# The second layer's last product turned, and the joint to the third layer rearranged

## The chip, the cores and the metric

One core of a Trainium2 chip runs the whole program. The metric is the device time of one execution in microseconds (us), the median of several runs.

## The reference, cut to what matters

Four graph layers follow one another, each with a residual and a layer norm over the 128 features. There are 8 graphs of 1024 nodes, x is (8, 1024, 128), and all share one 0/1 adjacency of 1024 x 1024.

```python
# layer 0: attention of h = x W + b_lin with itself, masked by adj; + b
# layer 1 (the "second layer"), S = adj, so that weighting = adj * adj
def _slconv(x, adj, S, W):
    support = jnp.einsum('bnf,fh->bnh', x, W)
    weighting = adj * S
    return jnp.einsum('nm,bmh->bnh', weighting, support)
h = relu(_slconv(x, adj, S, W1)); h = relu(_slconv(h, adj, S, W2)); return _slconv(h, adj, S, W3)
# layer 2 (the "third layer"): A_hat = (adj + I) scaled by the roots of the degrees
agg = jnp.einsum('nm,bmd->bnd', A_hat, features)
# then Linear(128 -> 256), batch norm, relu, Linear(256 -> 128), batch norm
# layer 3: attention with 4 heads, masked by adj
x = _layernorm(x + layer(x, ...), axis=-1)       # after each of the four
```

## The kernel before, in words

Every layer is a block in which the five engines run their own instruction streams and meet through semaphores; between two blocks all engines wait for each other. x of all graphs stays in SBUF (`keep.x_all`), the negated adjacency in bf16 (`keep.neg_a`), and its transpose in 32-bit form in `keep.a2t`, 8 tiles of 128 x 1024. Values that go through a fast 32-bit product (fp32r) are split into a high and a low part, and each product is done with both; plain fp32 products and transposes take longer per column.

**First layer, start.** SP issues the loads: x of graph 0, W, `bl` (b_lin), `bo` (b, spread over 128 partitions), eight blocks of the adjacency, the other graphs. `bl` and `bo` count on one semaphore, `bl_in`, and ACT waits for both before its first copy of a transposed x (`prepare`, L515), GpSimd too. `bl` is used by ACT at L517 only, `bo` by GpSimd at L583. DVE first negates three adjacency blocks (L626) and then does the low parts `hT_lo` (L618). PE: transposes of x (L420), the projection (L426), transposes of hT (L422), scores (L445).

**Second layer.** Four trips of two graphs (g = 0, 1). A list of jobs (`Order`) gives each a PSUM bank in turn and says which engine empties it. `over_nodes` (L831) fills a bank of 128 x 512 with 16 products of 512 columns: 8 node tiles, weights from the high and then the low part, moving operand a slice of `a2t`. A trip: `y1`, 2 banks a graph (x, in the second half of `n_hi` and `n_lo`); `h1` (L869), 48 products of 256 columns in all; `y2`, 4 banks a graph; `h2` (L841), `s3` (L853, fp32); then `z`, 2 banks a graph, over `n_hi`/`n_lo`. `z` comes out with features on partitions, so ACT copies it to `zt`, PE transposes it back (job `o`, L897, 16 transposes a trip), and DVE adds x and takes statistics (L1086, L92, L96) in four groups of 4 node tiles; GpSimd makes the terms (L143 to L148) and ACT normalises (L155).

**The joint.** Behind the last trip PE transposes the adjacency again (L906, 8 times 8 bf16 transposes, into 4 banks of PSUM), ACT (six) and DVE (two) copy it over `a2t` (L929, L1045), with the last trip's norms between them, GpSimd adds the identity to each diagonal block (L984), PE transposes the third layer's weights (L912, L914), and DVE copies and splits them (L1105, L1106, L719, L721).

**Third layer.** PE aggregates graph 0 (L1179, 32 products of 512 columns on `a2t`, weights `x_hi`, `x_lo`; graph 1 and every second one use `x_hi1`, `x_lo1` in the slab), then waits for `spread`, makes the degree products (L1187), aggregates graph 1, and so on. DVE first scales graph 1 (L1267), splits it (L1270, L1272) and fills `spread` (L1275). GpSimd turns the adjacency into penalties for the last layer (L1163).

**Addresses.** They follow from the order and the sizes of the allocations, in bytes of a partition. Low end: `x_all` at 16,512, ident at 65,664, `n_hi` of graph 0 at 68,288 (also the slab's start), its `n_lo` at 76,480, L0 `e_s` at 149,472; second layer: `w1_hi` 95,136, `w2_hi` 97,184, `n_hi`, `n_lo` of graph 1 at 107,424 and 115,616, `f_hi` of graph 0 at 123,808. High end: `a2t` 196,576, `x_hi` 186,240; `x_hi1` 142,016; L3 `e_s` 133,824. Tiles advance by 512 bytes or multiples. Their remainders by 512:

| tile | remainder by 512 |
|---|---|
| `a2t` (moving in `y1`, `y2`, `z`, aggregates) | 480 |
| `n_hi`, `n_lo` of graph 0; `x_hi1`, `x_lo1` | 192 |
| `n_hi`, `n_lo` of graph 1 | 416 |
| `x_hi`, `x_lo` | 384 |
| `f_*` and `w1_*`, `w2_*` of the second layer | 416 |
| L0 `e_s`; L3 `e_s` | 480; 192 |

Of the kernel before, what the change touches and what calls it, by code (L numbers as in the profile page):

```python
# [42 lines left out]
class Mem:  # L43
# [270 lines left out]
def layer0(nc, x, adj, W, b_lin, b_out, keep):  # L314
# [14 lines left out]
    with ExitStack() as ctx:  # L329
# [27 lines left out]
            "x_in0", "x_in1", "x_in", "bl_in", "zeroed", "ident_done", "neg_done", "w_in", "passed", "x_cur", "xb_done", "x_ps", "x_left",  # L357
# [29 lines left out]
        def _(sp):  # L387
# [6 lines left out]
            sp.dma_start(bl[:], b_lin.rearrange("(p o) -> p o", o=1)).then_inc(s["bl_in"], 16)  # L394
            sp.dma_start(bo[:], b_out.rearrange("(o c) -> o c", o=1).broadcast_to([P, C])).then_inc(s["bl_in"], 16)
# [7 lines left out]
        def _(pe):  # L403
            def prepare(b, par, j):
# [100 lines left out]
        def _(act):  # L505
            def prepare(b, par, j):
# [9 lines left out]
                elif kind == 1:  # L516
                    nc.scalar.activation(hT[:, part], bank, ACT.Identity, bias=bl[:]).then_inc(s["hT_done"], 1)  # L517
# [35 lines left out]
            act.wait_ge(s["bl_in"], 32)  # L553
# [5 lines left out]
        def _(pool):  # L559
# [7 lines left out]
            pool.wait_ge(s["bl_in"], 32)  # L567
# [44 lines left out]
        def _(dve):  # L612
# [80 lines left out]
class Order:  # L693
# [3 lines left out]
    def __init__(self, jobs):  # L697
        self.jobs = jobs
        self.index = {j: n for n, (j, _) in enumerate(jobs)}
        self.trip = {"p": len(jobs), "a": sum("a" in e for _, e in jobs), "d": sum("d" in e for _, e in jobs)}  # L700
# [4 lines left out]
    def count(self, who, job):  # L705

        n = self.index[job] + 1
        return n if who == "p" else sum(who in e for _, e in self.jobs[:n])
# [15 lines left out]
def layer1(nc, W1, W2, W3, after, l2, keep):  # L724
# [29 lines left out]
    with ExitStack() as ctx:  # L754
        m = Mem(nc, ctx, "l1")
        zt = m.sb("zt", [P, G, HALVES, BANK])
        zt_flat = zt[:].rearrange("p g n c -> p (g n c)")
        w2_f, w1_f, xs = zt_flat[:, 0:B1 * H2], zt_flat[:, B1 * H2:B1 * H2 + H1], zt_flat[:, 0:BC]
# [4 lines left out]
        n_hi, n_lo = [keep.n_hi, m.sb("n_hi1", [P, NT * H1], F32R)], [keep.n_lo, m.sb("n_lo1", [P, NT * H1], F32R)]  # L763
# [18 lines left out]
        p_w = bank(("o", 0, 0))  # L782

        def turned(mt):

            return ps[mt % 4][:].bitcast(BF16)

        @block.sync
        def _(sp):
# [4 lines left out]
            sp.dma_start(l2.w1_in[:], n1.rearrange("(k p) d -> p k d", p=P)).then_inc(s["next_in"], 16)  # L794
            sp.dma_start(l2.w2_in[:], n2).then_inc(s["next_in"], 16)
# [9 lines left out]
        def _(pe):  # L805
            pe.wait_ge(act_out, ap)
            pe.wait_ge(dve_out, dp)
            with pe.Fori(0, NB // G) as r:
# [47 lines left out]

                for g in range(G):
# [29 lines left out]
                for g in range(G):  # L887
                    emptied(("s3", g, HALVES - 1))
                    for n in range(HALVES):
                        over_nodes(("z", g, n), g, 0, n)  # L890
                for g in range(G):
                    for n in range(HALVES):
                        job = ("o", g, n)
# [1010 lines left out]
```

## Time and profile before

| | us |
|---|---|
| median of 3 runs (lowest to highest) | 1457.15 (1456.96 to 1460.64) |
| the profiled execution, its own time | 1457.73 |
| its span | 1455.9 |
| PE busy | 1404.2 (96%) |
| DVE busy | 1029.7 (71%) |
| ACT busy | 877.6 (60%) |
| GpSimd busy | 310.7 (21%) |

PE is TensorE's matmul, PEld its weight load, DVE VectorE, ACT ScalarE, POOL GpSimd, SP the queue that issues DMAs. A line such as L831 is a line of the kernel. Matmuls are pipelined and overlap in the profile, so a stage's cost per product is its length over its products. A trip of the second layer takes about 103 us; the first runs from 316.33 us to 419.25, the last from 625.07 to 728.05.

### The profile page before, as it was taken

The numbers are of one execution on the slowest core, as the hardware profiler recorded it, in microseconds if no ns is written. First come the engines' busy times: TensorE is split into PE (matmuls) and PEld (weight loads), VectorE is DVE, ScalarE is ACT, GpSimd is POOL, SyncE is SP. The second block draws the span as 40 slices with busy tenths as digits, with TensorE's granted clock in tenths as the row PEclk, the third lists the DMA queues.
The fourth block names the chain that finished last, engine by engine and source line by source line (L and its number), as shares of the span: only waits on it lengthen the run. The fifth ranks groups of instructions, "written<-read, shape, count | busy, mean of one in ns | idle before, by whom it ended". The sixth has DMA issues, their size and how long they took to land. (4 is left out here: it accounts for less than half of the span.)

```text
span 1455.9 us, 27370 instructions
## 1 busy us (share of the span) xinstructions
PE 1404.2 (96%) x9876; PEld 1104.5 (76%) x9876; DVE 1029.7 (71%) x2044; ACT 877.6 (60%) x1568; POOL 310.7 (21%) x524
## 2 busy tenths in 40 slices
PE   6999999999999999999979878999999999999997
PEld 4899999988888888888868646666666666666665
DVE  5988888863332342252278687898989999999896
ACT  3666666662132141141143566898989898989896
POOL 2234333430010010020082014022221212121112
PEclk9999999999999999999999998999999999999999
DMA  7000000010000000000000005434251515152510
GB/s 235 1 1 1 0 0 0 0 40 0 1 1 0 0 0 0 0 0 0 0 1 1 0 0 116 120 67 135 55 150 41 153 38 152 38 152 59 140 32 16
DMA packets 39679, 63.59 MB, mean 44 GB/s; under 512 B 4896, under 2 KB 22688, under 8 KB 39584
## 3 DMA queue, kind: packets, MB, share of 16 engines
q1 hardware_dynamic: 39072, 61.29, 16.1%
q0 software_dynamic: 512, 1.05, 0.4%
q8 instruction: 57, 0.93, 0.3%
q14 instruction: 38, 0.31, 0.1%
HBM read 39.26 MB, written 18.87 MB: 40 GB/s over the span
## 5 line engine op out<-in xcount | busy, mean ns | idle before, releaser
L1772 DVE CUSTOM_DVE_ANT_0 l_e_s<-l_pS,keep_neg_a 128x1024 f32<-128x1024 f32 x256 | 311.4, 1217 | 19.0 <-PE l_pS L1619 18.8
L1707 ACT ACTIVATE l_e_s<-l_e_s,l_rmin 128x1024 f32<-128x1024 f32 x256 | 296.3, 1158 | 11.8 <-DVE l_rmin L1772 9.7
L1602 PEld LDWEIGHTS l_pE<-keep_ident,l_e_s 128*128 128x128 f32 x2048 | 222.1, 141 | 92.5 <-issue 80.4
L1602 PE MATMUL l_pE<-keep_ident,l_e_s 128*128 128x128 f32 x2048 | 280.7, 279 | 2.6 <-ACT l_et L1715 1.5
L1619 PE MATMUL l_pS<-l_k,l_q 128*128 128x512 f32 x512 | 191.9, 456 | 5.2 <-DMA l_q<-l_lo_s 5.2
L1715 ACT COPY l_et<-l_pE 128x512 f32<-128x512 f32 x256 | 148.8, 581 | 31.0 <-PE l_pE L1602 29.2
L1781 DVE COPY l_et<-l_pE 128x512 f32<-128x512 f32 x192 | 131.9, 687 | 17.1 <-PE l_pE L1602 17.0
L525 ACT ACTIVATE l_e_s<-l_e_s,l_rmin 128x1024 f32<-128x1024 f32 x64 | 73.8, 1153 | 113.2 <-DVE l_rmin L647 113.2
L1633 PE MATMUL l_pV<-l_et,l_v_n 128*32 128x256 f32 x2048 | 136.4, 385 | 0.0
L461 PEld LDWEIGHTS l_pV<-l_h_n,l_et 128*128 128x128 f32 x992 | 119.3, 191 | 7.3 <-DVE first_y L661 1.9
L461 PE MATMUL l_pV<-l_h_n,l_et 128*128 128x128 f32 x992 | 121.6, 276 | 0.3 <-DVE first_y L661 0.2
L1052 DVE TENSOR_TENSOR l_f_lo<-l_ps,l_f_hi 128x512 fp32r<-128x512 f32 x48 | 32.5, 690 | 112.9 <-ACT l_f_hi L934 112.9
L831 PE MATMUL l_ps<-graph_a2t,first_n_hi 128*128 128x512 f32 x256 | 101.6, 397 | 1.0 <-DVEq L1093 1.0
L831 PE MATMUL l_ps<-graph_a2t,first_n_lo 128*128 128x512 f32 x256 | 101.2, 395 | 0.0
L1633 PEld LDWEIGHTS l_pV<-l_et,l_v_n 128*32 128x32 f32 x2048 | 53.7, 109 | 61.8 <-issue 37.8
L831 PE MATMUL l_ps<-graph_a2t,l_n_lo 128*128 128x512 f32 x256 | 100.6, 393 | 0.0
L831 PE MATMUL l_ps<-graph_a2t,l_n_hi 128*128 128x512 f32 x256 | 100.6, 393 | 0.0
L1619 PEld LDWEIGHTS l_pS<-l_k,l_q 128*128 128x128 f32 x512 | 80.0, 192 | 19.5 <-issue 14.0
L109 POOL TENSOR_TENSOR l_ln_ve<-l_ln_mv,l_ln_consts 128x2 f32<-128x2 f32 x32 | 6.2, 195 | 412.3 <-DVE l_ln_mv L96 412.3
L635 DVE TENSOR_TENSOR l_t_s<-l_pS,keep_neg_a 128x1024 f32<-128x1024 f32 x64 | 77.8, 1216 | 22.3 <-PE l_pS L445 21.8
L934 ACT ACTIVATE l_f_hi<-l_ps 128x512 fp32r<-128x512 f32 x48 | 27.8, 595 | 107.1 <-PE l_ps L831 106.9
L143 POOL TENSOR_TENSOR l_ln_ve<-l_ln_mv,l_ln_consts 128x4 f32<-128x4 f32 x16 | 3.2, 200 | 387.3 <-DVE l_ln_mv L96 387.1
(259 smaller groups left out, 2775.6 us busy)
## 6 DMA issues: line engine op xcount, KB each, us to landing
l_k<-k_stage SPq DMA_DIRECT2D x28, 512.0 KB, 8.5
l_q<-q_stage SPq DMA_DIRECT2D x56, 256.0 KB, 5.2
keep_x_all<-in_x SPq DMA_DIRECT2D x8, 512.0 KB, 7.1
l_a_f<-in_adj SPq DMA_DIRECT2D x8, 512.0 KB, 10.5
out_x<-l_y SPq DMA_DIRECT2D x32, 128.0 KB, 1.9
k_stage<-l_hi_s SPq DMA_DIRECT2D x7, 512.0 KB, 2.7
k_stage<-l_lo_s SPq DMA_DIRECT2D x7, 512.0 KB, 3.6
q_stage<-l_hi_s SPq DMA_DIRECT2D x7, 512.0 KB, 2.7
```

Source lines behind the costliest of these rows:

```text
L461: last = nc.tensor.matmul(sums(b, ib)[:, i2, :], et[ib % 2][:, j, i2 * P:(i2 + 1) * P], h_n[par][:, j, :], start=j == 0, stop=j == NT - 1)
L525: nc.scalar.activation(e_s[:, st % 4, :], e_s[:, st % 4, :], ACT.Exp, bias=rmin[:, st:st + 1], scale=-1.0, accum_out=rsum[:, st:st + 1]).t ...
L635: nc.vector.tensor_tensor(t_s[:, st % 4, :], pS[st % 2][:].rearrange("p a b -> p (a b)"), keep.neg_a[:, st, :], ALU.mult).then_inc(s["t_do ...
L831: last = nc.tensor.matmul(bank(job)[:], v[:, at:at + P], keep.a2t[:, t, n * BANK:(n + 1) * BANK], start=t == 0 and k == 0, stop=t == NT - ...
L1052: nc.vector.tensor_tensor(dst, bank(job)[:], as_f32(hi), ALU.subtract).then_inc(dve_out, 1)
L1602: last = nc.tensor.transpose(pE[k][:, j * P:(j + 1) * P], e_s[:, st % 4, (4 * k + j) * P:(4 * k + j + 1) * P], keep.ident[:])
L1619: last = nc.tensor.matmul(pS[st % 2][:, k, :], q4[:, h, at:at + P], k4[par][:, h, k * BANK:(k + 1) * BANK], start=True, stop=True)
L1633: last = nc.tensor.matmul(pV[h * HD:(h + 1) * HD, 0:PW], v_n[par][:, j, h * HD:(h + 1) * HD], et[ib % 2][:, h, j, :], start=j == 0, stop=j ...
L1707: nc.scalar.activation(e_s[:, st % 4, :], e_s[:, st % 4, :], ACT.Exp, bias=rmin[:, st:st + 1], scale=-1.0, accum_out=rsum[:, st // 8, st % ...
L1715: nc.scalar.copy(et[ib % 2][:, h, 0:4, i2 * P:(i2 + 1) * P], pE[0][:].rearrange("p (j i) -> p j i", i=P))\
L1772: nc.vector.tensor_tensor_reduce(out=e_s[:, st % 4, :], in0=pS[st % 2][:].rearrange("p a b -> p (a b)"), in1=keep.neg_a[:, 2 * ib + i2, :] ...
L1781: nc.vector.tensor_copy(et[ib % 2][:, h, 4:8, i2 * P:(i2 + 1) * P], pE[1][:].rearrange("p (j i) -> p j i", i=P))\
```

## The change

- `z` of the second layer becomes eight jobs, one for each tile of 128 nodes. `by_node` takes the tile of `a2t` as weights and both parts of `n` as the moving operand: 2 runs of 128 columns, 8 KB apart. A bank holds graph 0's high and low product and graph 1's. The `o` transposes and `zt` go. DVE adds x and the high part, then the low part. Norm groups are pairs of node tiles of both graphs.
- In the last trip the adjacency's first four blocks are transposed by PE between the last `z` jobs, into banks 0 to 3, the others behind it, into banks 4 to 7. All copies over `a2t` wait for the last product of `z`; ACT does five, DVE three. The last trip's norms of node tiles 4 to 7 (`LATE`) are left: y is written to `x_all`, and their statistics, terms and normalisation come at the head of the third layer, where DVE also splits the weights.
- `level_with` inserts a gap, so that `n_both`, graph 1's `n_both`, and the slab (and with it the third layer's `x_hi1`, `x_lo1` and all of the last layer's tiles) start at `a2t`'s remainder by 2048. The first and the last layers' tiles move up by 1,312 bytes. `x_hi`, `x_lo` are allocated right below `a2t`.
- `bl` counts on W's semaphore and `bo` on its own; ACT waits for `bl` at L517 only, GpSimd for `bo` alone. DVE does `hT_lo` of the first half before the first negation, the second half before the other two.

```diff
+    def level_with(self, address, period=2048):
+        base = -(-self.nc.sbuf_base // 32) * 32
+        gap = (address - base) % period // 4
+        if gap:
+            self.sb(f"gap{base}", [P, gap])
...
-            sp.dma_start(bl[:], b_lin.rearrange("(p o) -> p o", o=1)).then_inc(s["bl_in"], 16)
-            sp.dma_start(bo[:], b_out.rearrange("(o c) -> o c", o=1).broadcast_to([P, C])).then_inc(s["bl_in"], 16)
+            sp.dma_start(bl[:], b_lin.rearrange("(p o) -> p o", o=1)).then_inc(w_in, 16)
+            sp.dma_start(bo[:], b_out.rearrange("(o c) -> o c", o=1).broadcast_to([P, C])).then_inc(s["bo_in"], 16)
...
+                    if start and n == 0:
+                        act.wait_ge(w_in, 2 * 16)
                     nc.scalar.activation(hT[:, part], bank, ACT.Identity, bias=bl[:]).then_inc(s["hT_done"], 1)
...
-            act.wait_ge(s["bl_in"], 32)
...
-            for st in range(EARLY):
+            prepare(0, 0, 2)
+            negate(0)
+            prepare(0, 0, 3)
+            for st in range(1, EARLY):
                 negate(st)
-            for j in range(NP):
-                prepare(0, 0, j)
...
-    for g in range(G):
-        jobs += [(("z", g, n), "a") for n in range(HALVES)]
-    for g in range(G):
-        jobs += [(("o", g, n), "d") for n in range(HALVES)]
+    jobs += [(("z", i), "dd") for i in range(NT)]
...
+        m.level_with(keep.a2t_at)
+        n_both = [keep.n_both, m.sb("n_both1", [P, 2, NT * H1], F32R)]
...
+        BY_VECTOR = (2, 4, 6)
+        LATE = range(NT // 4, NT // 2)
...
+            def turn_adjacency(mt):
+                pe.wait_ge(dve_out, TRIPS * dp + order.count("d", ("z", mt)))
+                for t in range(NT):
+                    last = nc.tensor.transpose(turned(mt)[:, t * P:(t + 1) * P], keep.neg_a[:, t, mt * P:(mt + 1) * P], keep.ident_b[:])
+                last.then_inc(s["adj_ps"], 1)
...
+                def by_node(i, g):
+                    for t in range(NT):
+                        last = nc.tensor.matmul(bank(("z", i))[:, g * 2 * C:(g + 1) * 2 * C], keep.a2t[:, t, i * P:(i + 1) * P],
+                                                n_both[g][:, :, t * C:(t + 1) * C], start=t == 0, stop=t == NT - 1)
+                    if g == G - 1:
+                        last.then_inc(filled, 1)
...
+                emptied(("s3", 0, HALVES - 1))
+                for i in range(3):
+                    free(("z", i))
+                    by_node(i, 0)
+                emptied(("s3", G - 1, HALVES - 1))
+                for i in range(3):
+                    by_node(i, 1)
+                for i in range(3, NT):
+                    free(("z", i))
+                    for g in range(G):
+                        by_node(i, g)
+                    if last_trip and i >= NT // 2:
+                        turn_adjacency(i - NT // 2)
...
+            for mt in range(NT // 2, NT):
+                turn_adjacency(mt)
...
             def copy_adjacency(mt):
 
+                dve.wait_ge(filled, TRIPS * pp)
                 dve.wait_ge(s["adj_ps"], mt + 1)
...
+                    elif kind == "z":
+                        k = n // 2
+                        high_low = bank(job)[:].rearrange("p (g h c) -> p g h c", g=G, h=2)
+                        late = last and k in LATE
+                        x_i = x_both(r)[:, :, n, :]
+                        y_i = x_i if late else y[:, k % 2].rearrange("p (g t) c -> p g t c", g=G)[:, :, n % 2, :]
+                        dve.wait_ge(filled, r * pp + order.count("p", job))
+                        if n % 2 == 0 and not late:
+                            norm.wait_slot(dve, r * (NT // 2) + k)
+                        nc.vector.tensor_tensor(y_i, high_low[:, :, 0, :], x_i, ALU.add).then_inc(dve_out, 1)
+                        dve.wait_ge(dve_out, (r + 1) * dp + order.count("d", job) - 1)
+                        nc.vector.tensor_tensor(y_i, high_low[:, :, 1, :], y_i, ALU.add).then_inc(dve_out, 1)
+                        if n % 2 == 1 and not late:
+                            dve.wait_ge(dve_out, (r + 1) * dp + order.count("d", job))
+                            norm.vector(nc, dve, y[:, k % 2], r * (NT // 2) + k, k % 2)
...
+            for n, tiles in LATE:
+                l2.norm1.wait_slot(dve, n)
+                l2.norm1.vector(nc, dve, tiles, n, n % 2)
+            split_weights(nc, dve, ((l2.wt_f[:], l2.w1_hi[:], l2.w1_lo[:]),), s["w_split"])
             over_graphs(dve, 2, 0, step)
...
+        keep.a2t_at = nc.sbuf_top - 4 * NT * N
+        Mem(nc, ctx, "keep").level_with(keep.a2t_at)
```

## Rows read from the trace of the kernel before

**Rows 1.** The page: busy time of each engine, share of the span, instructions.

```profile
PE 1404.2 (96%) x9876; PEld 1104.5 (76%) x9876; DVE 1029.7 (71%) x2044; ACT 877.6 (60%) x1568; POOL 310.7 (21%) x524
```

**Rows 2.** Who PE waited for from 316 to 742 us: total, times, longest.

```profile
PE l2h_pA L1179 <- DVEq L1264: 8.4, 1, 8.4
```

**Rows 3.** Windows of trip one: y1, h1, y2, y2, h2, z, z, o; length first.

```profile
316.33:331.21 14.88, 14.88 (x64) 12.11 (x65) 7.43 (x13) 9.65 (x19) 3.00 (x8) 1.00 0.38 95
331.21:336.97 5.76, 5.76 (x49) 5.75 (x48) 4.76 (x7) 4.70 (x8) 0.00 (x0) 1.00 0.00 0
336.97:351.88 14.91, 14.91 (x66) 12.00 (x65) 3.54 (x6) 2.48 (x5) 0.00 (x0) 1.00 0.00 1
351.88:366.53 14.65, 14.65 (x65) 12.02 (x64) 2.77 (x4) 2.39 (x4) 0.00 (x0) 1.00 0.00 0
369.30:376.10 6.80, 6.80 (x31) 5.63 (x30) 2.07 (x3) 1.20 (x2) 0.00 (x0) 1.00 0.00 0
402.58:410.12 7.54, 7.54 (x35) 6.08 (x34) 0.69 (x1) 1.20 (x2) 0.00 (x0) 1.00 0.01 2
410.12:417.59 7.47, 7.47 (x34) 6.00 (x32) 0.00 (x0) 1.19 (x2) 0.00 (x0) 1.00 0.00 0
417.59:419.25 1.66, 1.66 (x17) 1.66 (x16) 0.75 (x2) 0.60 (x1) 0.00 (x0) 1.00 0.00 0
```

**Rows 4.** Timeline of the start: start, length, engine, line, count, idle before.

```profile
6.06 1.06 PE L420 MATMUL l_pS<-keep_ident,keep_x_all 128*128 128x128 f32 x4
...
9.51 0.58 ACT L515 COPY l_xT<-l_pX 128x512 f32<-128x512 f32 x1 [7.27 <-DMA l_bo<-in_L_gnn_b]
...
10.15 3.78 PE L426 MATMUL l_pS<-l_xT,l_w_f 128*128 128x512 f32 x4 [3.03 <-ACT l_xT L515]
10.81 2.34 DVE L626 TENSOR_SCALAR keep_neg_a<-l_a_f 128x1024 bf16<-128x1024 f32 x2 [8.54 <-DMA l_a_f<-in_adj]
...
15.33 0.69 DVE L618 TENSOR_TENSOR l_hT_lo<-l_hT,l_hT_hi 128x512 fp32r<-128x512 f32 x1 [0.67 <-ACT l_hT_hi L519]
```

**Rows 5.** DMA issues of the biases: count, KB, us from issue to landing.

```profile
l_bo<-in_L_gnn_b SPq DMA_DIRECT2D x1, 64.0 KB, 7.2
l_bl<-in_L_gnn_b_lin SPq DMA_DIRECT2D x1, 0.5 KB, 3.4
```

**Rows 6.** Windows: last z and o; third layer's aggregates, graphs 0 and 3.

```profile
711.29:728.05 16.76, 16.76 (x83) 13.82 (x82) 1.76 (x4) 2.99 (x5) 0.00 (x0) 1.00 0.00 0
741.93:750.86 8.93, 8.93 (x32) 7.14 (x33) 6.79 (x11) 0.00 (x0) 8.69 (x3) 0.83 0.01 2
773.06:780.53 7.47, 7.47 (x33) 6.00 (x32) 6.27 (x10) 3.36 (x6) 0.67 (x1) 1.00 0.00 0
```

**Rows 7.** Timeline of the joint and the third layer's opening.

```profile
727.67 0.87 DVE L92 BATCH_NORM_STATS2 l_ln_stats<-l_y 128x6 f32<-128x128 f32 x4
...
728.05 2.40 PE L906 MATMUL l_ps<-keep_ident_b,keep_neg_a 128*128 128x128 bf16 x40
...
728.70 2.86 ACT L929 ACTIVATE graph_a2t<-l_ps 128x1024 fp32r<-128x1024 bf16 x3 [1.59 <-PE l_ps L906]
...
737.46 1.19 DVE L1045 TENSOR_SCALAR graph_a2t<-l_ps 128x1024 fp32r<-128x1024 bf16 x1
...
739.29 1.95 POOL L984 TENSOR_TENSOR graph_a2t<-graph_a2t,keep_ident 128x128 fp32r<-128x128 f32 x4
...
739.55 0.56 DVE L721 TENSOR_TENSOR l_w_lo<-l_wt_f,l_w_hi 128x256 fp32r<-128x256 f32 x1
...
745.72 3.06 DVE L1275 TENSOR_SCALAR l_r_f<-keep_ident,l_dinv 128x128 f32<-128x128 f32 x8
```

**Rows 8.** PE on tile `e_s`, last and first layer: ns min/median/max.

```profile
L1602 PE MATMUL l_pE<-keep_ident,l_e_s x2048: 270/273/421, 891.4 to 1443.6; 128*128 128x128 f32 x187
L434 PE MATMUL l_pE<-keep_ident,l_e_s x512: 270/273/448, 23.4 to 307.6; 128*128 128x128 f32 x171
```

**Rows 9.** Line L1795: a 256-element operation from PSUM, ns min/median/max.

```profile
L1795 DVE TENSOR_TENSOR l_y<-l_p_prep,l_rinv x32: 424/425/426, 929.1 to 1449.4; 128x256 f32<-128x256 f32 x32
```

More of the change, by code:

```diff
@@ L699, in __init__ @@
         self.index = {j: n for n, (j, _) in enumerate(jobs)}
-        self.trip = {"p": len(jobs), "a": sum("a" in e for _, e in jobs), "d": sum("d" in e for _, e in jobs)}
+        self.trip = {"p": len(jobs), "a": sum(e.count("a") for _, e in jobs), "d": sum(e.count("d") for _, e in jobs)}
     def bank(self, job):
@@ L707, in count @@
         n = self.index[job] + 1
-        return n if who == "p" else sum(who in e for _, e in self.jobs[:n])
+        return n if who == "p" else sum(e.count(who) for _, e in self.jobs[:n])
     def before(self, job, back=8):
@@ L886, in _ @@
                 s3(1, 1)
[L887 to L893, printed above, removed]
-                        free(job)
-                        emptied(("z", g, n))
-                        for t in range(4):
-                            last = nc.tensor.transpose(bank(job)[:, t * P:(t + 1) * P], zt[:, g, n, t * P:(t + 1) * P], keep.ident[:])
-                        last.then_inc(filled, 1)
@@ new lines, in trip @@
+                emptied(("s3", G - 1, HALVES - 1))
[7 more added lines that the diff above has]
+                        turn_adjacency(i - NT // 2)
+            pe.wait_ge(act_out, ap)
+            pe.wait_ge(dve_out, dp)
+            with pe.Fori(0, TRIPS - 1) as r:
+                trip(r, False)
@@ L967, in _ @@
             trip(TRIPS - 1, True)
+            for mt in range(NT):
+                if mt not in BY_VECTOR:
+                    copy_adjacency(mt)
         @block.gpsimd
@@ L986, in trip @@
             def trip(r, last):
-                for g in range(G):
-                    for n in range(HALVES):
-                        norm.pool(nc, pool, (r * G + g) * HALVES + n, n)
-                        if last and (g, n) == (0, 1):
-                            for mt in range(4):
-                                add_eye(mt)
+                for k in range(NT // 2):
+                    if not (last and k in LATE):
+                        norm.pool(nc, pool, r * (NT // 2) + k, k % 2)
             with pool.Fori(0, TRIPS - 1) as r:
@@ L999, in _ @@
             trip(TRIPS - 1, True)
-            for mt in range(4, NT):
+            for mt in range(NT):
                 add_eye(mt)
@@ L1103, in _ @@
             trip(TRIPS - 1, True)
+            for mt in BY_VECTOR:
+                copy_adjacency(mt)
             dve.wait_ge(s["w_ps"], 1)
@@ L1121, in layer2_early @@
     l2.p1, l2.p2 = m.top("p1", [P, 3, l2.KH]), m.top("p2", [P, 3])
-    l2.x_hi, l2.x_lo = m.top("x_hi", [P, N], F32R), m.top("x_lo", [P, N], F32R)
     return l2
@@ L1874, in graph_layers @@
                 H1 = L1_W1.shape[1]
-                keep.n_hi, keep.n_lo = (f.sb(f"n_{k}0", [P, NT * H1], F32R) for k in ("hi", "lo"))
+                keep.n_both = f.sb("n_both0", [P, 2, NT * H1], F32R)
+                keep.n_hi, keep.n_lo = (keep.n_both[:, k, :] for k in range(2))
                 keep.y0, keep.norm0 = f.sb("y", [P, 2, 2, C]), RowNorm(f, 2)
                 layer0(nc, x, adj, L0_W, L0_b_lin, L0_b, keep)
-                l2 = layer2_early(Mem(nc, graph, "l2"), L2_W1.shape[0])
+                l2 = layer2_early(TopMem(nc, graph, "l2"), L2_W1.shape[0])
                 layer1(nc, L1_W1, L1_W2, L1_W3, (L2_W1, L2_W2, (L2_b1, L2_g1, L2_be1), (L2_b2, L2_g2, L2_be2), L3_W), l2, keep)
```

107 lines of the change are left out of this document (50 added, 57 removed).

## Prediction

> **What bounds the kernel now.** I read the page's busy shares first. PE is busy 96% of the span [rows 1], so time leaves the kernel only where PE stands still or where a PE product gets shorter. The waits of PE from 316 to 742 us come next: one wait of 8.4 us stands out, at the joint of the second and third layers [rows 2]. The windows of the second layer's first trip then show what a product costs there, as length over products, since busy times of pipelined products overlap [rows 3]. A bank over nodes takes 16 products of 512 columns. The timeline of the first layer's start shows ACT idle until a DMA lands [rows 4, 5]. The joint and the third layer's opening are read from windows and the timeline [rows 6, 7].
>
> From [rows 3], per product: `y1` 14.88/64 = 233 ns; `y2` 14.91/64 = 233 (graph 0) and 14.65/64 = 229 (graph 1); `z` 7.54/32 = 236 and 7.47/32 = 233; but `h2`, also 512 columns, 6.80/30 = 226.7 ns. `h1`, 256 columns and its own weight load each, costs 5.76/48 = 120 ns. Graph 0's `z`, which follows fp32 work, is 0.07 us longer than graph 1's; I count 0.09 us for a switch back from fp32.
>
> **1. The turned product.** Now `z` and its transposes take 7.54 + 7.47 + 1.66 = 16.67 us of a trip [rows 3]. Afterwards 8 banks x 2 graphs x 8 = 128 products of 256 columns replace 64 of 512 and the 16 transposes go. No row shows this product; `h1` is the same shape and type, at 120 ns. From below 113 ns (half of 226.7); from above 127 ns (`h1` plus the 6.6 ns by which 233 exceeds 226.7, for an operand in two runs 8 KB apart or badly placed). I take 120, the nearest row: 128 x 0.120 + 0.09 = 15.45 us, 1.22 us less per trip, 3.7 us over the first three trips (the last is counted below). DVE covers its side: two adds of about 0.43 us per bank [rows 9] are 0.9 us, and the statistics of a pair of banks are 0.87 us [rows 7] and, as I estimate, a third of that more for their aggregates: some 3.0 us in 3.84 us of PE. Without that cover PE has eight banks of slack; a lag goes to the next trip's `y1` evacuations, which `h1` wants only 14.6 us later.
>
> **2. Parts aligned.** The addresses of the kernel section give a pattern. `h2` and `h1`, whose weights and moving tile leave the same remainder by 512 (416 and 416), run at 226.7 and 120 ns. The products on `a2t` (remainder 480) against 192, 416 or 384 run at 229 to 236 [rows 3, 6]. The change puts `n_both`, `x_hi`, `x_lo` and the slab at `a2t`'s remainder. If the pattern is a cause, `y1` and `y2` fall from 14.88 + 29.56 = 44.44 us to 192 x 0.2267 = 43.52 us per trip, 3.6 us over four trips (the switch after fp32 of three trips is in it). The third layer's aggregates go from about 7.47 to 7.25 us, seven times, 1.5 us [rows 6]. Bounds: nothing, and 5.1 us. I take 5.1. The Trainium skill ("TensorE: Matmul & The Clock Gate", Part 2, the LDWEIGHTS step) says that PE has two independent SBUF read ports and that loading the next weights steals nothing from the running product; by it placement is worth 0 and the sum below 1444.4. The trace does not agree, as equal products stand 9 ns apart.
>
> The same gap moves the first and last layers' tiles by 1,312 bytes against the identity. fp32 transposes read from remainder 480 in the first layer and 192 in the last have the same median of 273 ns [rows 8], so I cost that at nothing. The last layer's score operands move together.
>
> **3. The joint.** Now the last trip's `z` starts at 711.29 and the third layer's PE at 741.93 us: 30.64 us [rows 6]. After: 15.45 us of `z`; three adjacency blocks inside it, 24 transposes at up to 60 ns (40 in 2.40 us [rows 7]) = 1.4 us; then the copies, which may start only when the last product is done, since they overwrite its weights. ACT has five, at 0.93 us apart and 1.01 us for the last (three in 2.86 us): 0.2 + 3.7 + 1.0 = 4.9 us. DVE adds bank 7 (0.9) and copies three at 1.19: 4.7 us, and the two weight copies some 0.7 more. GpSimd's last diagonal add is 0.45 (four in 1.95 us), the block boundary 0.7 (741.24 to 741.93), semaphores 0.15: 6.2 us. PE's own remaining work, 40 transposes and four of fp32, is 2.8 us and hidden. Sum 15.45 + 1.4 + 6.2 = 23.05 us: 7.6 us less.
>
> **4. Moved into the third layer.** DVE gets two groups of statistics (0.87 us and about 0.25 for the aggregates, each) and the weight split (0.56 for its subtraction [rows 7], about 0.3 for its cast of the same size), 3.1 us ahead of everything queued there: scaling of graph 1, its two parts and the eight `spread` tiles, which end at 745.72 + 3.06 = 748.78, 6.85 us into the layer [rows 7]. PE waits for `spread` before the degree products, begun 8.93 us into the layer [rows 6]. Afterwards `spread` is ready at 3.1 + 6.85 = 9.95 us, PE starts a little later, at 10.0: it stalls and 1.1 us is given back. ACT's eight normalisations end before the degree products; GpSimd's penalties start some 4 us later but are wanted by the last layer only. DVE is then late by as much as PE, and its 6.3 us in an aggregate of 7.47 leave slack.
>
> **5. The bias wait.** PE has both groups of transposes done by 6.06 + 1.06 = 7.12 us, but ACT starts on the first only at 9.51, when `bo` has landed, 7.2 us after its issue; `bl`, issued ahead of it, takes 3.4 us [rows 4, 5]. After, PE's first projection starts behind its own second group of transposes, 7.12 instead of 10.15: 3.0 us. DVE's new order puts the first `hT_lo` ahead of the negation it would wait for; the second comes behind one negation of 1.17 us, at about 13.2 instead of 16.0 us [rows 4]. Gain 2.8 us, for DVE's first mask (L635) too. Bounds 0 (another load becomes the limit) and 3.0.
>
> **Sum.** 3.7 + 3.6 + 1.5 + 7.6 - 1.1 + 2.8 = 18.1 us. The profiled execution took 1457.73 us (span 1455.9), 0.6 above the median of 1457.15: 1439.6 us.
>
> **Rivals.**
> A, the sum: 1439.6, own range 1436 to 1443; 0.57.
> B, placement does nothing, or the turned product is one of the badly placed. For it: graph 1's `z` has 416 against 480 and costs 233, its `y2` 229, so the remainder is not all. Without the 4.8 us of placement (the switch of 0.3 stays) 1444.4; with 512 products at 127 ns, 3.4 us more, 1447.8. Chance 0.18. The Trainium skill's port rule, named above, would lead here.
> C, more new wait than I count: after the stall PE falls back to its 1.2 GHz level, as in the opening window, where the granted clock was 0.83 and 32 products took 8.93 us instead of 7.47 [rows 6]: 1.5 us; and DVE's queue runs longer than 3.1 us by up to its whole length again. Together 1.5 to 4.5 us: 1441.1 to 1444.1; 0.12.
> D, the head's gain is eaten by the loads of x and adjacency, which the first graph's steps also wait for: 1442.4; 0.07.
> E, slower: the two-run operand is read as two products. It decides from 120 + 18,100/512 = 155 ns per product. At the price of two 128-column fp32 products (16 transposes in 1.66 us, 104 ns each) it would be 208 ns: 45 us more, 1485. Nothing in the trace shows an operand in two runs on PE; the bytes per run are 512, as for weights. Chance 0.04.
> F, gain and new waits cancel (1453 to 1461): 0.02.
>
> **Numbers.** About 0.3% (4.4 us) is what a measurement tells from no change. A to D are faster: 0.92 with C and D at their worst ends lost; F same, some of E's lower prices too: 0.04; slower 0.04. The range reaches from A's lower end to B's upper: 1435 to 1448.
>
> **What would show it.** `h1`-like spacing (120 ns) in the 128 products of `z`, a trip's `z` of 15.45 us; `y1`, `y2` and the aggregates at 226.7 ns for either graph; from the last trip's `z` to the third layer 23.0 us; PE's degree products 10.0 us into that layer; ACT's first copy at 6.3 us and DVE's second `hT_lo` starting near 12.5 us; the last layer's length as before. Wrong would be: `z` products above 127 ns, remainders without effect, DVE still finishing pair norms when the adjacency copies should run, or a longer last layer from the 1,312 bytes.

## The result and the profile after

The changed kernel took 1444.59 us (median of four runs, 1443.23 to 1446.74), the kernel before 1457.06 beside it: ratio 0.9908, interval 0.989 to 0.9926. That is 12.5 us faster where 17.5 from the median were forecast. The profiled execution took 1443.63 us, 14.1 less than that of before and 4.0 more than the 1439.6 of the sum.

The page of the changed kernel: busy time of each engine. PE does 192 more products in 9.6 us less.

```profile
PE 1394.6 (97%) x10068; PEld 1110.4 (77%) x10068; DVE 1046.0 (73%) x2093; ACT 868.0 (60%) x1551; POOL 311.1 (22%) x524
```

Windows cut at the same places of the program in both traces tell where the 14.1 us are. The columns are length; busy time of PE, PEld, DVE, ACT and POOL with instructions; granted clock; DMA share; GB/s. First the changed kernel: up to the second layer's first product, to the last trip's `z`, to PE's start in the third layer, its first aggregate, the rest up to the last graph's hidden products, those with the wait for the statistics, the products of the second linear map, and the last layer.

```profile
0.00:313.90 313.90, 298.94 (x2209) 268.95 (x2209) 267.49 (x504) 185.44 (x331) 113.15 (x150) 0.99 0.09 28
313.90:701.60 387.70, 387.70 (x2240) 342.56 (x2241) 144.78 (x317) 103.23 (x191) 23.31 (x57) 1.00 0.02 4
701.60:727.20 25.60, 19.81 (x199) 19.43 (x198) 16.54 (x57) 8.59 (x14) 8.32 (x23) 0.96 0.00 1
727.20:736.93 9.73, 9.73 (x32) 7.81 (x33) 5.50 (x12) 3.29 (x8) 9.40 (x7) 0.74 0.01 2
736.93:806.35 69.42, 69.42 (x313) 57.36 (x312) 53.88 (x72) 24.41 (x41) 23.69 (x7) 1.00 0.00 0
806.35:815.83 9.48, 5.76 (x26) 4.32 (x24) 7.69 (x16) 6.47 (x11) 0.57 (x1) 0.91 0.00 0
815.83:851.22 35.39, 30.28 (x65) 13.04 (x65) 25.65 (x43) 19.62 (x19) 1.15 (x4) 0.89 0.00 0
851.22:1441.80 590.58, 572.98 (x4992) 396.89 (x4992) 524.49 (x1077) 516.96 (x939) 131.53 (x279) 0.99 0.35 90
```

The same windows of the kernel before. The joint, from 711.29 to 741.93 (30.64 us), and the first aggregate of 8.93 us are left out, as [rows 6] has their edges:

```profile
0.00:316.33 316.33, 301.20 (x2208) 270.25 (x2209) 266.15 (x504) 185.43 (x331) 112.81 (x150) 0.99 0.09 28
316.33:711.29 394.96, 394.96 (x2096) 337.62 (x2097) 132.43 (x281) 109.75 (x203) 23.33 (x57) 1.00 0.02 4
...
750.86:821.37 70.51, 70.51 (x313) 57.31 (x312) 54.62 (x72) 24.41 (x41) 22.47 (x6) 1.00 0.00 0
821.37:830.76 9.39, 5.64 (x25) 4.32 (x23) 7.60 (x16) 6.39 (x11) 0.58 (x1) 0.98 0.00 0
830.76:865.07 34.31, 29.19 (x65) 12.73 (x65) 25.64 (x43) 19.52 (x19) 1.15 (x4) 0.95 0.00 0
865.07:1455.90 590.83, 572.65 (x4992) 397.37 (x4992) 524.63 (x1077) 517.29 (x939) 131.60 (x279) 0.99 0.36 90
```

Before minus after, us: 2.43 at the start, 7.26 in the second layer, 30.64 - 25.60 = 5.04 at the joint, 8.93 - 9.73 = -0.80 in the first aggregate, 1.09, -0.09, -1.08, 0.25. The -1.08 goes with the clock: the same products in the same order, granted 0.89 instead of 0.95.

The second layer, windows of the changed kernel: `y1` of trip zero, `y2` of graph 0 and graph 1 in it, and its turned `z`.

```profile
313.90:328.53 14.63, 14.63 (x64) 12.11 (x65) 7.43 (x13) 9.64 (x19) 3.00 (x8) 1.00 0.40 96
334.28:348.82 14.54, 14.54 (x67) 12.03 (x65) 3.54 (x6) 2.47 (x5) 0.00 (x0) 1.00 0.01 1
348.82:363.32 14.50, 14.50 (x65) 12.02 (x64) 2.77 (x4) 2.39 (x4) 0.00 (x0) 1.00 0.00 1
399.32:414.76 15.44, 15.44 (x132) 15.44 (x130) 10.35 (x39) 3.90 (x9) 4.23 (x11) 1.00 0.01 2
```

`z` takes 15.44 us where 15.45 were forecast, 120 ns per product; `y2` takes 29.04 (14.91 + 14.65 before [rows 3]).

The start of the changed kernel, timeline: start, length, engine, line, tiles, count, idle before.

```profile
5.95 0.59 ACT L539 COPY l_xT<-l_pX 128x512 f32<-128x512 f32 x1 [3.71 <-PE l_pX L444]
...
9.53 2.35 POOL L608 TENSOR_TENSOR l_xb<-keep_x_all,l_bo 128x1024 f32<-128x1024 f32 x1
...
10.25 2.18 DVE L643 TENSOR_TENSOR l_hT_lo<-l_hT,l_hT_hi 128x512 fp32r<-128x512 f32 x1 [7.98 <-ACT l_hT_hi L545]
...
12.96 0.68 DVE L643 TENSOR_TENSOR l_hT_lo<-l_hT,l_hT_hi 128x512 fp32r<-128x512 f32 x1
...
13.69 0.50 PE L469 MATMUL l_pS<-l_hT_hi 128*128 128x512 f32 x1 [2.17 <-DVE l_hT_lo L643]
```

ACT starts 3.56 us earlier than at 9.51 [rows 4]. The first scores come at 13.69 instead of 16.08 us, 2.4 earlier. One DVE operation that takes 0.69 us elsewhere (its like at 12.96 takes 0.68) took 2.18, beside GpSimd's addition.

The joint of the changed kernel, timeline from ACT's last copy of the adjacency on:

```profile
722.38 1.06 ACT L973 ACTIVATE graph_a2t<-l_ps 128x1024 fp32r<-128x1024 bf16 x1
...
724.33 0.87 DVE L116 BATCH_NORM_STATS2 l_ln_stats<-keep_x_all 128x6 f32<-128x128 f32 x4 [0.64 <-PEq L777]
724.36 0.20 POOL L1202 MEMSET l2h_ones<- 128x128 f32 x1 [0.39 <-SPq L1173]
...
726.83 0.43 DVE L747 TENSOR_TENSOR l_w_lo<-l_wt_f,l_w_hi 128x256 fp32r<-128x256 f32 x1
...
727.20 0.77 PE L1225 MATMUL l2h_pA<-graph_a2t,l_x_hi 128*128 128x512 f32 x1 [5.79 <-DVEq L1314]
...
730.34 2.43 DVE L1327 TENSOR_SCALAR l_r_f<-keep_ident,l_dinv 128x128 f32<-128x128 f32 x8
```

DVE and GpSimd are in the third layer at 724.3, PE only at 727.20. It waits for an increment by DVE's queue (L1314), and DVE issues that behind the moved statistics and the weight split; the last of these runs from 726.83 to 727.26, so the increment went out once it had begun. Graph 0's parts, which the increment announces, were there since the second layer. The kernel before has the same increment (L1264): PE's one wait of 8.4 us ended with it [rows 2]. There nothing stood ahead of it in the block. The last line of the fence is `spread`, ready at 732.77.

### The profile page after: what moved, and what is told of

Its sections match the earlier page's. It is cut to its first block and busy times, and to the rows that moved or that the text cites. A ratio compares the mean times of both kernels' runs of the same rounds, so it can differ in the third digit from the quotient of the medians.

```text
span 1441.8 us, 27800 instructions
## 1 busy us (share of the span) xinstructions
PE 1394.6 (97%) x10068; PEld 1110.4 (77%) x10068; DVE 1046.0 (73%) x2093; ACT 868.0 (60%) x1551; POOL 311.1 (22%) x524
## 5 line engine op out<-in xcount | busy, mean ns | idle before, releaser
L1763 ACT ACTIVATE l_e_s<-l_e_s,l_rmin 128x1024 f32<-128x1024 f32 x256 | 296.5, 1158 | 12.5 <-DVE l_rmin L1828 10.5
L1837 DVE COPY l_et<-l_pE 128x512 f32<-128x512 f32 x192 | 131.8, 687 | 17.8 <-PE l_pE L1658 17.5
L866 PE MATMUL l_ps<-graph_a2t,first_n_both 128*128 128x512 f32 x384 | 88.7, 390 | 1.0 <-DVEq L1134 1.0
L866 PE MATMUL l_ps<-graph_a2t,l_n_both 128*128 128x512 f32 x384 | 88.3, 389 | 0.0
L866 PEld LDWEIGHTS l_ps<-graph_a2t,l_n_both 128*128 128x128 f32 x384 | 72.1, 188 | 14.9
L866 PEld LDWEIGHTS l_ps<-graph_a2t,first_n_both 128*128 128x128 f32 x384 | 71.6, 188 | 15.6 <-POOLq L1010 1.1
```

Source lines behind the costliest of these rows:

```text
L866: last = nc.tensor.matmul(bank(job)[:], v[:, at:at + P], keep.a2t[:, t, n * BANK:(n + 1) * BANK], start=t == 0 and k == 0, stop=t == NT - ...
L1763: nc.scalar.activation(e_s[:, st % 4, :], e_s[:, st % 4, :], ACT.Exp, bias=rmin[:, st:st + 1], scale=-1.0, accum_out=rsum[:, st // 8, st % ...
L1837: nc.vector.tensor_copy(et[ib % 2][:, h, 4:8, i2 * P:(i2 + 1) * P], pE[1][:].rearrange("p (j i) -> p j i", i=P))\
```

## Experiments

"Theory P" below is that equal remainders of weights and moving tile matter; all kernels start from the changed one. Each group of kernels was timed beside the kernel before on the same chip, and the groups ran on different chips: medians of two groups tell less than the stages do.

**Graph 0 released first.**

```diff
                 if isinstance(b, int) and b == 0:
-                    for name in ("xs_done", "x_hi", "x_lo"):
-                        dve.sem_inc(s[name], 1)
                     return
...
+            for name in ("x_lo", "x_hi", "xs_done"):
+                dve.sem_inc(s[name], 1)
             for n, tiles in LATE:
                 l2.norm1.wait_slot(dve, n)
```

> The changed kernel, with one edit: DVE releases graph 0 of the third layer (its part x_lo is there since the second layer) before the moved norm statistics and the weight split, not behind them. Nothing is left out. Theory Q (what was missed is the queue): in the changed kernel PE waits at the layer's start until 727.20 us only for this release, while DVE and GpSimd begin at 724.3. PE then starts its first aggregate near 724.5 to 724.8, 2.4 to 2.7 us earlier; the spread tiles are ready at 732.8 and the degree products begin after 8.9 to 9.7 us of aggregate, at 733.4 or later, so no new stall; the end comes 2.4 to 2.7 us earlier, near 1442.0 against the changed kernel's median of 1444.6. Rival J (the joint itself: the block boundary and PE's own start after standing still cost it): the first aggregate still starts at 727, time unchanged within 0.5 us. Rival S (the stall only moves): PE starts early but then waits for spread before the degree products, gain below 1 us.

Measured: 1445.00 us (1440.65 to 1445.15), ratio 0.9906 (0.9892 to 0.992). The 1442.0 expected did not show: the median is no better than the changed kernel's 1444.59 from another chip, and the runs spread over 4.5 us, so the time alone decides nothing. The windows from the last `z` to PE's start and over the first aggregate, and the timeline, do:

```profile
702.57:725.45 22.88, 19.81 (x199) 19.43 (x198) 13.71 (x38) 8.59 (x14) 6.73 (x17) 1.00 0.00 1
725.45:734.42 8.97, 8.97 (x32) 7.26 (x33) 8.34 (x29) 3.30 (x8) 7.30 (x12) 0.81 0.01 2
```

```profile
725.45 0.47 PE L1225 MATMUL l2h_pA<-graph_a2t,l_x_hi 128*128 128x512 f32 x1 [3.07 <-DVEq L1374]
...
725.59 0.88 DVE L116 BATCH_NORM_STATS2 l_ln_stats<-keep_x_all 128x6 f32<-128x128 f32 x4 [0.92 <-PEq L777]
...
731.60 2.43 DVE L1325 TENSOR_SCALAR l_r_f<-keep_ident,l_dinv 128x128 f32<-128x128 f32 x8
...
734.42 1.83 PE L1233 MATMUL l2h_pH<-l_r_f,l2h_ones 128*128 128x128 f32 x15
```

PE now starts with the other engines: 22.88 us from the last `z` instead of 25.60, 2.72 less. The aggregate keeps more of its clock (0.81 against 0.74) and takes 0.76 less. Theory Q holds; J falls, and S too, as the degree products (L1233) follow the aggregate at once. It is close: `spread` (L1325) is ready at 734.03, 0.39 us before PE wants it, and only because this aggregate ran at 0.81 of the clock. At the 7.27 us of a later aggregate, as an estimate, PE would be there at 732.7 and wait 1.3 us. The same 22.88 us (once 22.89) stood in all four profiles with this edit, 25.60 or 25.61 in the two of the changed kernel and in those with only the weights or the bias wait altered.

**Placement undone.**

```diff
-        if gap:
+        if False:
             self.sb(f"gap{base}", [P, gap])
```

> The changed kernel without the two gaps that give n_both and the slab the adjacency's remainder by 512 bytes; they return to remainders 192 and 416 (a2t keeps 480), all else as changed. Nothing is left out. Theory P (equal remainders make the product on the adjacency faster): y1 back to about 14.9 us a trip, y2 to about 14.9 and 14.6, the third layer's odd graphs (their x parts lie in the slab) to 7.45, even ones stay at 7.25: 3.6 + 0.7 = 4.3 us more; the turned z either stays at 120 ns (time 1448.9) or goes to 127 (1452). Rival N (placement does nothing and the products run at 226.7 ns since some other part changed): spacing and time unchanged, 1444.6.

Measured: 1447.11 us (1444.16 to 1450.46), ratio 0.9937 (0.9923 to 0.995). Windows: `y1` of graph 0 and graph 1 in trip one, `z` of trip zero, an aggregate of the third layer whose parts lie in the slab:

```profile
414.81:422.28 7.47, 7.47 (x34) 6.01 (x33) 3.11 (x12) 3.79 (x9) 2.23 (x6) 1.00 0.00 1
422.28:429.60 7.32, 7.32 (x33) 6.01 (x32) 1.38 (x2) 1.20 (x2) 0.00 (x0) 1.00 0.00 0
399.66:414.81 15.15, 15.15 (x131) 15.15 (x130) 10.12 (x39) 3.90 (x9) 4.01 (x11) 1.00 0.01 2
...
760.03:767.49 7.46, 7.46 (x34) 6.00 (x32) 6.09 (x9) 3.56 (x6) 2.85 (x1) 1.00 0.00 0
```

`y1` and `y2` go from 14.53 and 29.04 to 14.79 and 29.58 us, so P holds for them and N falls. But `z` is faster without the placement: 15.15, not 15.44. The turned product has the adjacency as weights, and at equal remainders it takes 120 ns, here 117.5. So placement gave 0.84 us per trip in `y` and the products behind it and took 0.29 back. By stages it is worth 4 x 0.55 = 2.2 us there and 1.0 in the third layer's aggregates (51.95 against 50.95 us over seven), 3.2 together; the medians of the two kernels, from different chips, differ by 2.5. The 4.3 expected had taken `z` as unchanged or slower.

**The third layer's weights.**

```diff
+    m.top("pad_w1", [P, 72])
     l2.w1_hi, l2.w1_lo = m.top("w1_hi", [P, H], F32R), m.top("w1_lo", [P, H], F32R)
+    m.top("pad_w2", [P, 64])
     l2.w2 = m.top("w2", [P, H])
```

> The changed kernel with the third layer's weights moved: w1_hi and w1_lo 288 bytes lower, so that they leave the remainder 224 by 512 of a_hi and a_lo; the fp32 weights w2 544 bytes lower, so that they leave r_f's remainder of 480 (before they left 0 and the moving tile 480). Nothing is left out. Theory P: the hidden products, which went from 226.7 ns before to 233 ns in the changed kernel, return to 226.7 (2.80 to 2.73 us per graph of 12, some 0.6 us in all, 1444.0). Whether fp32 products depend on it is open: by P their spacing of about 0.44 us per 512 columns would fall by 1 to 2%, 0.3 us in all; by rival F (fp32 is bound by its passes) it stays. Rival N: hidden products stay at 233 ns, as the slowdown comes from elsewhere.

Measured: 1444.10 us (1442.59 to 1445.29), ratio 0.9907 (0.9892 to 0.9922). Twelve hidden products of the changed kernel (first fence) and of this one:

```profile
756.05:758.85 2.80, 2.80 (x14) 2.25 (x13) 2.13 (x3) 0.61 (x1) 2.72 (x2) 1.00 0.00 0
```

```profile
757.56:760.28 2.72, 2.72 (x13) 2.25 (x12) 2.21 (x3) 0.44 (x1) 2.64 (x2) 1.00 0.00 0
```

Twelve of these at 226.7 ns are 2.72 us, as P says. Moving the graph's tiles had put these operands at unequal remainders: a loss of 0.4 us in the changed kernel that no step of the sum held. The fp32 products stay open: their stretch took 35.7 us here and 35.4 in the changed kernel, but at 0.88 instead of 0.89 of the clock, which can hide the 0.3 us looked for.

**Release and weights together.**

> The edits of the early release and of the moved weights together. If they are independent, as theories Q and P say, the gains add: about 2.5 + 0.6 = 3.1 us below the changed kernel, 1441.5. Rival: the last graph's statistics or DVE set the end of the hidden stretch, so that the 0.6 us does not add: 1442.1.

Measured: 1441.90 us (1439.64 to 1443.17), ratio 0.9886 (0.9871 to 0.9902), near the 1441.5 expected. From the last `z` to the last graph's hidden products 100.76 us instead of 104.75.

**Which distance counts.** Two offsets were changed in the alignment calls and one tile was padded, for three kernels; this is the first:

```diff
-        Mem(nc, ctx, "keep").level_with(keep.a2t_at)
+        Mem(nc, ctx, "keep").level_with(keep.a2t_at + -512)
...
-        m.level_with(keep.a2t_at)
+        m.level_with(keep.a2t_at + 256)
...
+    m.top("pad_x", [P, 256])
     l2.x_hi, l2.x_lo = m.top("x_hi", [P, N], F32R), m.top("x_lo", [P, N], F32R)
```

> The changed kernel with tiles at other distances from the adjacency (which stays at remainder 480 by 512, 2016 by 2048). Graph 0's parts n_both and the slab 512 bytes lower (remainder 480 by 512, 1504 by 2048), graph 1's parts 256 bytes higher (224 by 512), the third layer's x_hi and x_lo for even graphs 1024 bytes lower (480 by 512). Nothing is left out. If equal remainders by 512 are the rule: y1 and y2 of graph 0 stay at 7.26 us per graph, the third layer's graphs all at 7.26, graph 1's y at 7.4 to 7.5, its z at 117.5 ns instead of 120. If the period is 2048 (rival): graph 0's y and the odd graphs of the third layer rise to 7.4 or 7.5 as well.

> The changed kernel with small offsets from the adjacency's remainder by 512: graph 0's parts and the slab at +32 bytes, graph 1's parts at +64, the third layer's even x_hi and x_lo at -256. The weights of the hidden products and their moving tiles both end at remainder 256. Nothing is left out. If only the exactly equal remainder is fast: y of both graphs at 7.4 to 7.6 us, all graphs of the third layer at 7.3 to 7.5, hidden products at 226.7 ns, z at 117.5 ns. If a neighbourhood of 64 bytes does too: y and odd graphs stay at 7.26. If hidden products stay at 233, equality is not the rule and the absolute place is.

> The changed kernel with graph 0's parts and the slab at -128 bytes from the adjacency's remainder by 512, graph 1's at +128, the third layer's even x_hi and x_lo at -64; the hidden products' weights at 448 against moving tiles at 96. Nothing is left out. By the rule of equal remainders every product on the adjacency is slow (7.4 to 7.6 us of 32), z at 117.5 ns and hidden at 229 to 236 ns. If the sign or the size of the distance matters, the two graphs of y differ.

Measured, one run each: 1445.08, 1447.76 and 1450.79 us; the windows count here. In trip one of the first of them, `y1` of graph 0 (-512) and graph 1 (+256), and an aggregate on the padded tile (-1024); in the second, `y1` of graph 0 (+32) and graph 1 (+64), and one bank of `z` for graph 0 and for graph 1:

```profile
416.19:423.47 7.28, 7.28 (x34) 6.01 (x33) 2.83 (x12) 3.79 (x9) 2.00 (x6) 1.00 0.00 1
423.47:430.73 7.26, 7.26 (x34) 6.01 (x33) 1.45 (x3) 1.20 (x2) 0.00 (x0) 1.00 0.00 0
...
770.33:777.60 7.27, 7.27 (x33) 6.01 (x32) 5.98 (x10) 2.94 (x5) 0.00 (x0) 1.00 0.00 1
```

```profile
418.36:425.82 7.46, 7.46 (x34) 6.02 (x33) 3.17 (x13) 3.78 (x9) 2.40 (x6) 1.00 0.00 1
425.82:433.29 7.47, 7.47 (x34) 6.02 (x32) 1.38 (x2) 1.20 (x2) 0.00 (x0) 1.00 0.00 0
414.65:415.60 0.95, 0.95 (x11) 0.95 (x10) 0.92 (x3) 0.00 (x0) 0.92 (x1) 1.00 0.00 0
415.60:416.50 0.90, 0.90 (x10) 0.90 (x9) 0.83 (x4) 0.33 (x1) 0.29 (x2) 1.00 0.00 0
```

All distances, the part's address less the adjacency's, folded to within 128 bytes of a multiple of 256, with the kernel before and the one with placement undone; products after a switch from fp32 are left out, but for graph 0's `y1`, 0.03 us longer by it:

| distance | 32 products of 512 columns, us | 8 turned products of 256, us |
|---|---|---|
| 0 (also -1024, -512, -256, +256) | 7.25 to 7.30, once 7.43 | 0.96 |
| +32 | 7.46 | 0.945 |
| +64 | 7.47 | 0.905 |
| 128 either way | 7.42 to 7.47 | 0.945 to 0.955 |
| -96 | 7.46 | not tried |
| -64 | 7.32 to 7.35 | 0.94 |
| -32 | 7.46 to 7.47 | 0.94 |

Graph 1 at +256 stayed fast against what was expected at this period: it is 256 bytes, not 512. Only the equal place is fast for 512 columns, -64 comes near it, and for the turned product it is the slowest of all. The hidden products say it less cleanly. At unequal remainders twelve take 2.79 to 2.81 us. At 256 against 256, in the second kernel, they take 2.75 and not the 2.72 that 226.7 ns each would give: 5 or 6 of the twelve stand 226 to 227 ns apart, the others, the first ones above all, 224 to 236. Why those are off was not found.

**The bias wait back.**

```diff
-                    if start and n == 0:
-                        act.wait_ge(w_in, 2 * 16)
...
+            act.wait_ge(w_in, 2 * 16)
+            act.wait_ge(s["bo_in"], 16)
             for j in range(NP):
                 prepare(0, 0, j)
             walk(act, STEPS, 1, 0, step)
```

> The changed kernel with ScalarE's wait for the bias loads put back ahead of its first copy (for both loads, as before); VectorE keeps its new order and GpSimd its wait for the output bias. Nothing is left out. By the sum's head term the first scores come about 2.8 us later than in the changed kernel (13.7 to near 16.0 to 16.5 us), and ScalarE's first copy at 9.5 instead of 5.95. Rival O (VectorE's new order gives most of it): the first scores come within 1 us of 13.7.

Measured: 1444.89 us, one run. The first scores came at 15.99 us, 2.3 later than in the changed kernel, and ScalarE's first copy at 9.45: rival O falls, the wait alone sets this. But the second layer's first product came at 315.09 against 313.90, half of that. So four kernels were timed together, with and without the wait, on two bases (the changed kernel, and the one with release and weights):

> The changed kernel as it is, timed again beside the next three kernels so that they stand on the same chip. Expected by all theories: its median again near 1444.6, ratio near 0.991; its profile gives one more sample of the first graph of the first layer, whose second graph's first product has begun between 49.9 and 52.8 us in the profiles of the kernels with the new head, and at 52.8 in that of before.

> The changed kernel with ScalarE waiting for both bias loads ahead of its first copy, as before (VectorE's order stays new). Nothing is left out. In one profile the first scores came 2.3 us later (15.99 instead of 13.69 us), but the second graph began only 1.2 us later, as the granted clock fell less between 22 and 34 us. Theory H (the head's gain reaches the end whole): slower than the changed kernel by 2.3 us, near 1447. Theory K (the earlier start is paid back by the clock while PE waits for VectorE and the adjacency's rows): same within 1 us, 1444 to 1445.5.

> The early release of graph 0 together with the moved weights, a second time, beside the changed kernel on the same chip. Nothing is left out. Expected from the stages of the first profile (last z to the last graph's hidden products 100.76 instead of 104.75 us): 3 to 4 us below the changed kernel, near 1441. If only part reaches the end, as in the first medians, 2.7 us.

> The early release and the moved weights with ScalarE's bias wait put back. Nothing is left out. Theory H: 2.3 us above the kernel with both edits, near 1443.5. Theory K: same as that kernel within 1 us. The pair repeats the comparison of the wait on a second base, so that the mean of the two differences tells 2.3 us from none.

| kernel | median of its runs, us | ratio to before |
|---|---|---|
| changed kernel | 1447.39 (1443.22 to 1448.38) | 0.9926 (0.9912 to 0.994) |
| the wait put back | 1444.97 (1443.92 to 1447.18) | 0.9917 (0.9904 to 0.9931) |
| release and weights | 1440.92 (1438.45 to 1441.83) | 0.9879 (0.9864 to 0.9894) |
| release and weights, wait put back | 1441.30 (1439.18 to 1441.56) | 0.9883 (0.9868 to 0.9898) |

Putting the wait back costs -2.4 us on one base and +0.4 on the other. Each interval is some 2 us either way, so the second pair alone would leave room for 2.3; the mean of the two, -1.0, does not, and theory H falls. Theory K's "same within 1 us" holds in the second pair only. Release and weights together beat the changed kernel here by 6.5 us with intervals apart; the stages account for 4.0, and the earlier medians differ by 2.7. This is the fastest version of the study, 16.8 us below the 1457.68 of before beside it.

Where the head start goes is read in the first graph. DVE's timeline beside GpSimd's addition for graph 1, with release and weights (early head, first fence) and with the wait put back in the changed kernel (second fence):

```profile
21.45 2.05 POOL L602 COPY l_xc<-keep_x_all 128x1024 f32<-128x1024 f32 x1 [9.52 <-DMA keep_x_all<-in_x]
23.57 2.69 POOL L608 TENSOR_TENSOR l_xb<-l_xc,l_bo 128x1024 f32<-128x1024 f32 x1
23.96 2.85 DVE L651 TENSOR_SCALAR keep_neg_a<-l_a_f 128x1024 bf16<-128x1024 f32 x1
26.85 1.23 DVE L660 TENSOR_TENSOR l_t_s<-l_pS,keep_neg_a 128x1024 f32<-128x1024 f32 x1
```

```profile
22.98 2.69 POOL L608 TENSOR_TENSOR l_xb<-l_xc,l_bo 128x1024 f32<-128x1024 f32 x1
...
24.50 2.25 DVE L672 CUSTOM_DVE_ANT_0 l_e_s<-l_e_s,l_t_s 128x1024 f32<-128x1024 f32 x1
27.29 0.68 DVE L651 TENSOR_SCALAR keep_neg_a<-l_a_f 128x1024 bf16<-128x1024 f32 x1
28.00 1.23 DVE L660 TENSOR_TENSOR l_t_s<-l_pS,keep_neg_a 128x1024 f32<-128x1024 f32 x1
```

Windows over the first graph, in the same order:

```profile
12.00:54.00 42.00, 34.87 (x202) 28.87 (x202) 38.07 (x56) 21.19 (x39) 7.31 (x6) 0.92 0.46 140
```

```profile
12.00:54.00 42.00, 36.67 (x210) 29.57 (x209) 37.65 (x58) 23.64 (x43) 6.86 (x6) 0.96 0.46 139
```

GpSimd's addition follows a copy (L602) that waits for the load of graph 1, which no head start moves, and ends at 26.3 or 25.7. The early head meets it with a negation that takes 2.85 us instead of 0.68; the late one with an operation of 2.25 instead of 1.22. DVE's next mask stands at 26.85 against 28.00: 1.15 us of the 2.3 are left.

How much of that arrives? Over the ten profiles with the early head the second layer begins at 313.43 to 316.27 us (mean 314.98), over the four with the late one, that of before among them, at 315.09 to 316.40 (mean 315.74): 0.8 us apart, less than either group spreads. Much of the spread goes with the clock granted from 12 to 54 us. It was 0.96 in five of the early profiles (mean start 314.42) and 0.92 in four (315.50); 0.96 in two of the late ones (315.12) and 0.92 in two (316.37). At the same clock the early head is 0.7 and 0.9 us ahead, and it is not the cooler one: both values come with either head, 0.94 in the mean of both groups. So theory K's clock, though these two fences look like it, is not what takes the head start. The wait beside GpSimd takes half; what takes the last 0.3 to 0.5 us was not found.

## Why the prediction was right or wrong

**The turned product** was right: 16.67 to 15.44 us a trip, 3.7 us over three trips, 120 ns per product as in `h1`. Rival E fell with it. That 120 is the slow place for it was not foreseen; `h1`, the row that it was taken from, has equal remainders too (416 and 416), so it gave the right price for this place.

**Parts aligned** was right in size against before. `y1` and `y2` gave 3.3 of the 3.6 us, with 0.16 more in `h2`; the aggregates 1.4 of 1.5 (52.34 to 50.95 us over seven). Rival B fell: 32 equal products differ by 0.2 us, by nothing but where the tiles lie. By the two independent read ports of the Trainium skill ("TensorE: Matmul & The Clock Gate", Part 2, LDWEIGHTS) they would take the same time, and the trace does not agree. Two things were missed: the change moved the hidden products' operands apart (-0.4 us), and the remainder counts by 256 bytes with the other sign for the turned product. So the whole placement, against the same kernel without it, was worth 3.2 us by stages, not the 5.1 taken.

**The joint** was wrong as it stands: 5.0 us, not 7.6. The working inside it was right, as PE starts 22.88 us after the last `z` once released, against 23.05 in the sum, and the copies of ACT took 4.69 us of 4.9. What failed is the step that joins it to "moved into the third layer": "PE waits for `spread` before the degree products", with the moved work costed against that wait alone. DVE's queue also holds graph 0's release, which costs nothing itself but stands behind the same 2.9 us. [rows 2] named it, as what PE's longest wait had ended with, and the prediction took that row for the joint's stall, without asking what L1264 is. PE began 2.72 us late, and cooler (0.74 against 0.81): 0.76 us more in the first aggregate, where rival C had put 1.5.

**The wait for spread** (-1.1 us) was wrong. `spread` was ready 8.44 us after DVE's start (724.33 to 732.77), not 9.95: the moved work took 2.84 us instead of 3.1, scaling and splitting 3.17 instead of 3.79, the eight tiles 2.43 instead of 3.06. With graph 0 released first, PE's 8.97 us of aggregate outlast it by 0.39. The stall foreseen there stood ahead of the aggregate instead and was larger.

**The bias wait** was wrong where it counts. At the first scores it gave 2.4 us of the 2.8; GpSimd's addition, now beside the first `hT_lo`, had stretched that by 1.5. But 2.3 us there are some 0.8 at the second layer and none that the timed pairs can tell. That this pair of profiles shows 2.43 us is chance: the granted clock over the first graph happened to be 0.96 in the one (313.90) and 0.92 in the other (316.33). Rival D had the outcome and a part of the cause: from 13 to 54 us no wait of PE or DVE in the changed kernel ends with a load, but the load of graph 1 fixes when GpSimd works, and DVE stands still beside it.

**The last layer** was right: 590.58 against 590.83 us, unchanged by the 1,312 bytes. The clock in the linear map's stretch (-1.1 us) was in no step. Nor is it peculiar to this profile: from the second linear map's first product to the last layer's first, nine of the fourteen profiles took 42.0 to 42.4 us, the changed kernel's two among them, and five took 40.8 to 41.2, that of before among them. What decides between the two was not found.

The sum of 18.1 was 4.0 us too large for this profile: 2.6 at the joint, 0.8 in the cooler aggregate, 0.4 in the rest of the hidden stretch, 0.4 at the head, 1.1 by the clock in the linear map, 0.1 in small change, less the 1.1 of the stall that did not come and 0.3 that the last layer gained. So the way and about 70% of the size were right, and the range held. Some of that is luck. The profiled 1443.6 lies in rival C's span (1441.1 to 1444.1), whose mechanism, a longer new wait and a cooler clock behind it, is nearest to what happened; the median of 1444.6 lies above C and is covered only by the bounds of rival B, whose mechanism fell.

## What to carry to other kernels

When work is moved into an engine's queue, list everything that this queue issues behind it, increments without work of their own first, and put those that announce finished things ahead. The row of a long wait names what ended it: look that line up before pricing the wait. A head start of a pipeline is worth what is left at its next fixed event, a load or another engine's turn, so follow it there before it enters a sum. Before a difference is put down to the clock, see whether the clock differs between the groups, not only between two profiles. And when a tile is moved to suit one product, look at every other product that reads it or its neighbours.

## What the runs showed of the hardware

A product of 512 columns with fp32r operands took 226.7 ns when weights and moving tile started at the same place by 256 bytes (`y1`, `y2`, aggregates, the hidden products at 224 against 224) and 229 to 236 ns otherwise; the hidden products at 256 against 256 bytes, 229 ns in the mean, are the exception. One of 256 columns took 113 ns at +64 bytes and 120 at the same place. An operand in two runs 8 KB apart cost nothing visible (120 ns, as in `h1`). Why the place matters was not found.

Some DVE operations stand still while GpSimd works: `hT_lo`, begun at 10.25 beside an addition that ends at 11.88, ends at 12.43, and the negation begun at 23.96 ends 0.55 us behind the addition's end at 26.26, so that each, 0.7 us long by itself, did most of its work only then. The Trainium skill ("SBUF — State Buffer", SBUF: two separate sides) has the rule that a DVE operation in a two-port mode, or one with two SBUF inputs against a GpSimd operation that reads SBUF, and the GpSimd operation lock each other out for a whole instruction. By that rule, the trace agrees for `hT_lo`, which reads two SBUF tiles. That the negation ran in a two-port mode no run shows; it would fit that 1,024 columns take it the time that 512 take `hT_lo`.
